# Row means of a residual moved from a GpSimd pass into a later bias, and a token sum made of row-pair additions

### What does this kernel compute?

```python
def _L0_attn_ref(x, W, b):
    x_tran = jnp.matmul(x, W) + b
    weights = jnp.einsum('bsd,btd->bst', x_tran, x)
    lw = _loc_weights(steps)                     # 1 / distance, 0 on the diagonal
    weights = jnp.exp(jnp.tanh(weights * lw)) * off_diag
    weights = weights / (jnp.sum(weights, axis=-1, keepdims=True) + EPS)
    return jnp.matmul(weights, x)

def _L0_ffn_ref(h, gate_w, w1, b1, w2, b2):
    router_logits = h.mean(axis=1) @ gate_w      # the mean over all tokens
    ...                                          # softmax, top 2 of 8 experts, weights combine
    for e in range(E):
        hmid = gelu(h @ w1[e] + b1[e])
        out = out + combine[:, e] * (hmid @ w2[e] + b2[e])
    return out

x = x + _layernorm(_L0_attn_ref(_layernorm(x), W, b))
x = x + _layernorm(_L0_ffn_ref(_layernorm(x), gate_w, w1, b1, w2, b2))
```

### What does the change do?

GpSimd no longer takes the row mean term off the residual of blocks 0 to 6. VectorE stores the term of each block in a new small tile, mkall, and subtracts it from nbias when the last normalisation of that block is set up, so that the addition of the normalised output takes it off. The raw residual is stored to DRAM when h of the block is ready; block 6 reaches xres by two transfers where GpSimd had written it. Block 7 keeps its subtraction on GpSimd. The token sum of h, before one reduction over the four tiles of a block (128x1024 to 128x256) and an addition of 128x256, is now two additions of 128x512 (one row pair each, one in step 14 and one in step 15 of a spread epilogue), into a sum of twice the width that the router's mean takes by two more pairs of products.

```diff
--- before.py
+++ after.py
@@ -126,6 +126,7 @@
         vsc = sb("vsc", [P, TB])
         dene = sb("dene", [P, TB])
         nbias = sb("nbias", [P, TB])
+        mkall = sb("mkall", [P, (NB - 1) * TB])
         vtmp = sb("vtmp", [P, 2, TB])
         meanT = sb("meanT", [P, KD])
         rc = sb("rc", [P, 16])
@@ -138,9 +139,10 @@
         accs = accx[:, 0:TB * (D + 1)].rearrange("p (t w) -> p t w", t=TB)
         ph, pl = (phl[:, :, part, 0:2 * IB] for part in range(2))
         gbias = [zbuf[:, u, 0:IB].bitcast(F16) for u in range(2)]
-        hsum, htot = (lw[:, LWA - (2 - n) * D:LWA - (1 - n) * D] for n in range(2))
+        hsum = lw[:, LWA - 2 * D:LWA]
         xtf = accx[:, 0:BLK]
         tsum = accx[:, TB * (D + 1):TB * (D + 1) + 4 * D]
+        htot = tsum[:, 0:D]
         spare = accx[:, AXW:AXT]
         ltoe = spare[:, 0:D].rearrange("p (r c) -> p r c", r=4)
         Wh, Wl = (spare[:, n * D:(n + 1) * D].bitcast(F16).rearrange("p (k n) -> p k n", k=KD) for n in (1, 2))
@@ -184,7 +186,7 @@
         mixed = sem("mixed")
         own_low = sem("own_low")
         m_half = sem("m_half")
-        mk_set = sem("mk_set")
+        shift_raw = sem("shift_raw")
         hbias_ok = sem("hbias_ok")
         h_ok = sem("h_ok")
         hhi_ok = sem("hhi_ok")
@@ -445,7 +447,7 @@
                                                part[:, i * D:(i + 1) * D]).then_inc(landed, 16)
             load_x_again(0)
             for b in range(NB - 2):
-                sp.wait_ge(x1_kept, b + 2)
+                sp.wait_ge(h_ok, TB * (b + 1))
                 sp.dma_start(x1keep[b], xs.rearrange("p t d -> p (t d)")).then_inc(x1_out, 16)
                 sp.wait_ge(x1_out, 16 * (b + 1))
                 load_x_again(b + 1)
@@ -456,6 +458,10 @@
             for b in range(NB - 2):
                 for h in range(2):
                     sp.dma_start(xres[:, TB * b + HP * h:TB * b + HP * h + HP, :], half_kept(b, h)).then_inc(xlast_in, 16)
+            sp.wait_ge(h_ok, TB * (NB - 1))
+            for h in range(2):
+                at = TB * (NB - 2) + HP * h
+                sp.dma_start(xres[:, at:at + HP, :], half_rows(NB - 2, h)).then_inc(xlast_in, 16)
             sp.wait_ge(epi_ok, NB - 1)
             h_transposes(NB - 2, ht_in)
 
@@ -513,7 +519,6 @@
                 pool.memset(vmat[:, :].rearrange("p (t w) -> p t w", w=VW)[:, :, c:c + 2], 1.0).then_inc(ones_col, 1)
             pool.memset(ones[:, :], 1.0).then_inc(consts, 1)
             pool.memset(tcol[:, :], 1.0 / S).then_inc(consts, 1)
-            pool.memset(mk[:, :], 0.0).then_inc(x1_kept, 1)
             pool.memset(nbias[:, :], 0.0).then_inc(ht_in, 1)
             pool.iota(rev[:, :], [[-1, E]], base=E, channel_multiplier=0,
                       allow_small_or_imprecise_dtypes=True).then_inc(consts, 1)
@@ -544,17 +549,10 @@
                     ln_x(2 * m + u, u)
             pool.wait_ge(vh_ok, NB)
 
-            def finish_x1(b):
-
-                if b < NB - 2:
-                    x1, src = xs, xs
-                elif b == NB - 2:
-                    x1 = bass.AP(xres, b * TB * D, [[NT * D, P], [D, HP], [HP * D, 2], [1, D]])
-                    src = xs.rearrange("p (q h) d -> p q h d", h=2)
-                else:
-                    x1, src = xblock(b), xblock(b)
-                less = bass.AP(mk, 0, [[TB, P], [1, TB], [0, D]]) if b != NB - 2 else bass.AP(mk, 0, [[TB, P], [2, HP], [1, 2], [0, D]])
-                pool.tensor_tensor(x1, src, less, ALU.subtract).then_inc(x1_kept, 1)
+            def finish_last():
+
+                x1 = xblock(NB - 1)
+                pool.tensor_tensor(x1, x1, bass.AP(mk, 0, [[TB, P], [1, TB], [0, D]]), ALU.subtract).then_inc(x1_kept, 1)
 
             def part_power(n, u, ts):
 
@@ -564,11 +562,6 @@
             for b in range(NB - 1):
                 for u in range(2):
                     power(NB + 2 * b + u, u)
-                pool.wait_ge(mk_set, b + 1)
-                pool.wait_ge(h_ok, TB * (b + 1))
-                if b == NB - 2:
-                    pool.wait_ge(pv_ok, NP * (NB - 1))
-                finish_x1(b)
             def tile_power(at, u, t):
 
                 part_power(3 * NB - 2 + at, u, slice(t, t + 1))
@@ -583,7 +576,7 @@
             pool.wait_ge(mk_ok, 1)
             pool.wait_ge(h_tile, TB - 1)
             pool.wait_ge(h_last, 1)
-            finish_x1(NB - 1)
+            finish_last()
 
             pool.wait_ge(route_ok, 1)
             ex = pool.value_load(eidx[0:1, 0:1], min_val=0, max_val=E - 1)
@@ -887,7 +880,8 @@
             for t in range(TB - 1):
                 pe.wait_ge(h_tile, t + 1)
                 if t == 0:
-                    mean_part(hsum, ones[:, 0:1], first=True)
+                    mean_part(hsum[:, 0:D], ones[:, 0:1], first=True)
+                    mean_part(hsum[:, D:2 * D], ones[:, 0:1])
                 mean_part(accs[:, t, 0:D], ones[:, 0:1])
             pe.transpose(acc[:, 2, 0:E * FT], b1rows[:, :], identf[0:E * FT, 0:E * FT]).then_inc(b1t_ok, 1)
             pe.wait_ge(z_ok, NB * NP)
@@ -1496,9 +1490,11 @@
                     done = counted(ve.scalar_tensor_tensor(out=xs[:, t], in0=rows(b)[:, t], scalar=kfac[:, t:t + 1],
                                                            in1=xs[:, t], op0=ALU.mult, op1=ALU.add))
                 if part != 0:
-                    ve.wait_ge(x1_kept, b + 1)
-                    ve.tensor_tensor(mk[:, :], mv[:, 0, :, 0], kfac[:, :], ALU.mult).then_inc(mk_set, 1)
                     ve.wait_ge(ec, done)
+                    order = [[1, HP], [HP, 2]] if b >= MB else [[2, HP], [1, 2]]
+                    counted(ve.tensor_tensor(bass.AP(mkall, b * TB, [[(NB - 1) * TB, P]] + order),
+                                             mv[:, 0, :, 0].rearrange("p (q r) -> p q r", r=2),
+                                             kfac[:, :].rearrange("p (q r) -> p q r", r=2), ALU.mult))
 
             def epi_x1_stats(b, part=None):
                 norm_stats(lambda t: xs[:, t], NB + 2 * b + 1, 1, part)
@@ -1511,15 +1507,16 @@
                 ve.scalar_tensor_tensor(out=hbias[:, :], in0=mv[:, 1, :, 0], scalar=-1.0, in1=rstd[:, 1, :],
                                         op0=ALU.mult, op1=ALU.mult).then_inc(hbias_ok, 1)
 
-            def epi_h_sum(b):
-                ve.wait_ge(h_ok, TB * (b + 1))
-                total = ve.tensor_reduce(hsum if b == 0 else htot, rows(b).rearrange("p t d -> p d t"), AX_X, ALU.add)
-                if b == 0:
-                    total.then_inc(hs_ok, 1)
-                else:
+            def epi_h_sum(b, part):
+
+                pair = rows(b)[:, HP * part:HP * part + HP]
+                total = hsum.rearrange("p (t d) -> p t d", t=HP)
+                ve.wait_ge(h_ok, TB * b + HP * part + HP)
+                if b > 0 and part == 0:
                     ve.wait_ge(hs_ok, b)
-                    ve.wait_ge(ec, counted(total))
-                    ve.tensor_tensor(hsum, hsum, htot, ALU.add).then_inc(hs_ok, 1)
+                    ve.wait_ge(ec, counted(ve.tensor_tensor(total, total, pair, ALU.add)))
+                elif part == 1:
+                    ve.tensor_tensor(total, total if b > 0 else rows(b)[:, 0:HP], pair, ALU.add).then_inc(hs_ok, 1)
 
             def epi_h_lo(b):
                 ve.wait_ge(hhi_ok, b + 1)
@@ -1550,7 +1547,8 @@
                 if jp == h_at - 1:
                     epi_h_bias(b)
                 if jp == sum_at:
-                    epi_h_sum(b)
+                    for part in range(2):
+                        epi_h_sum(b, part)
                 if jp == low_at:
                     epi_h_lo(b)
 
@@ -1572,8 +1570,8 @@
                     epi_x1_stats(b, jp - 10)
                 if jp == 12:
                     epi_h_bias(b)
-                if jp == 15:
-                    epi_h_sum(b)
+                if jp in (14, 15):
+                    epi_h_sum(b, jp - 14)
                 if jp == NP:
                     epi_h_lo(b)
 
@@ -1715,7 +1713,7 @@
                 late_split(jp - 1)
                 epilogue(NB - 2, jp)
             late_split(NP - 1)
-            ve.wait_ge(xlast_in, 16 + 32 * (NB - 2))
+            ve.wait_ge(xlast_in, 16 + 32 * (NB - 1))
 
 
             def part_stats(src, n, u, ts):
@@ -1919,7 +1916,10 @@
             def fin_shift(b):
                 ve.wait_ge(rstd_ok, PF + b + 1)
                 ve.scalar_tensor_tensor(out=nbias[:, :], in0=mv[:, 0, :, 0], scalar=-1.0, in1=rstd[:, 0, :],
-                                        op0=ALU.mult, op1=ALU.mult).then_inc(nbias_ok, 1)
+                                        op0=ALU.mult, op1=ALU.mult).then_inc(shift_raw, 1)
+                ve.wait_ge(shift_raw, b + 1)
+                ve.tensor_tensor(nbias[:, :], nbias[:, :], mkall[:, b * TB:(b + 1) * TB] if isinstance(b, int) else
+                                 mkall[:, bass.ds(b * TB, TB)], ALU.subtract).then_inc(nbias_ok, 1)
 
             def fin_add(b):
                 ve.wait_ge(fc, (TB + 1) * (b + 1))
```

(2 more changed lines are left out.)

### What did one profiled run look like?

How to read it: one execution, slowest core, us unless ns; L and a number is a source line. 1 busy time by engine, 2 the same in 40 slices (tenths; PEclk the granted TensorE clock), 3 DMA queues, 4 the chain that set the end, 5 groups by cost and what they waited for, 6 DMA issues and landing times.

```text
span 1037.5 us, 25600 instructions
## 1 busy us (share of the span) xinstructions
PE 1013.3 (98%) x9569; PEld 703.9 (68%) x9569; DVE 919.9 (89%) x1521; ACT 720.8 (69%) x844; POOL 104.5 (10%) x109
## 2 busy tenths in 40 slices
PE   8999999999999999999999999998999999999997
PEld 5666666667767767767767766675677777777765
DVE  8999799989899899999989998778998898898876
ACT  5665545688988988888888874535468668668642
POOL 2222001000100000000000000115600000000000
PEclk9999999999999999999999999999999999999999
DMA  8100001000010020020010015057100000000001
GB/s 305 51 0 0 1 1 41 20 2 0 18 43 1 0 61 0 0 61 0 1 53 8 0 46 158 6 163 172 46 2 21 8 13 20 0 20 20 0 21 41
DMA packets 44714, 36.96 MB, mean 36 GB/s; under 512 B 20544, under 2 KB 42880, under 8 KB 44288
## 3 DMA queue, kind: packets, MB, share of 16 engines
q1 hardware_dynamic: 43776, 36.16, 11.5%
q10 hardware_dynamic: 896, 0.30, 0.1%
HBM read 24.88 MB, written 7.37 MB: 31 GB/s over the span
## 4 chain that ended last, share of the span: by engine, by line
PE 79%; DVE 11%; ACT 7%; issue 2%; DMA 1%; POOL 0%; SPq 0%; ACTq 0%; DVEq 0%
PE sc L653 24%; PE sc L917 15%; PE acc L770 4%; PE acc L772 4%; PE acc L771 4%; PE acc L988 4%; PE acc L990 4%; PE acc L989 4%; PE acc L665 3%; PE acc L667 3%; PE acc L669 3%; DVE zbuf L1364 2%; PE sc L642 2%; ACT zbuf L1047 2%; ACT ebuf L1052 1%
## 5 line engine op out<-in xcount | busy, mean ns | idle before, releaser
L1047 ACT ACTIVATE zbuf<-zbuf 128x1024 f32<-128x1024 f32 x128 | 135.1, 1056 | 114.9 <-DVE zbuf L1364 114.6
L1364 DVE TENSOR_TENSOR zbuf<-sc,lw 128x1024 f32<-128x1024 f32 x128 | 156.3, 1221 | 41.2 <-PE sc L653 39.1
L653 PE MATMUL sc<-xtTh,xnTh 128*128 (+1 forms) x508 | 151.1, 379 | 1.1 <-ACT xnTh L1086 1.1
L653 PE MATMUL sc<-xtTh,xnTl 128*128 (+1 forms) x508 | 151.1, 379 | 0.0
L653 PE MATMUL sc<-xtTl,xnTh 128*128 (+1 forms) x508 | 151.1, 379 | 0.0
L917 PE MATMUL sc<-xtTh,vmat 128*128 (+1 forms) x512 | 141.5, 379 | 0.0
L1052 ACT ACTIVATE ebuf<-zbuf 128x1024 f32<-128x1024 f32 x128 | 135.3, 1057 | 4.7
L529 POOL TENSOR_TENSOR rstd<-vtmp,half 128x4 f32<-128x4 f32 x28 | 36.2, 1294 | 735.9 <-DVE vtmp L1327 408.7
L770 PE MATMUL acc<-vmat,phl 128*128 (+1 forms) x480 | 97.4, 221 | 5.3 <-ACT accx L1139 2.8
L1418 DVE SCALAR_TENSOR_TENSOR phl<-ebuf,zbuf 128x1024 f16<-128x1024 f32 x80 | 97.2, 1215 | 3.9 <-ACT zbuf L1113 3.9
L771 PE MATMUL acc<-vmat,phl 128*128 (+1 forms) x480 | 97.1, 219 | 0.0
(11 more groups left out here) (299 smaller groups left out, 2790.7 us busy)
## 6 DMA issues: line engine op xcount, KB each, us to landing
xres<-in_L_attn_x_dram SPq DMA_DIRECT2D x8, 512.0 KB, 7.2
xn_f<-in_L_attn_x_dram SPq DMA_DIRECT2D x14, 256.0 KB, 2.9
lw<-in_L_ffn_w_dram SPq DMA_DIRECT2D x14, 256.0 KB, 5.1
out_dram<-xres SPq DMA_DIRECT2D x7, 512.0 KB, 2.9
x1keep<-xn_f SPq DMA_DIRECT2D x6, 512.0 KB, 2.6
xres<-x1keep SPq DMA_DIRECT2D x12, 256.0 KB, 5.5
xnTh<-in_L_ffn_w_dram SPq DMA_DIRECT2D x8, 256.0 KB, 4.3
xnTl<-in_L_ffn_w_dram SPq DMA_DIRECT2D x8, 256.0 KB, 6.3
```

What stands on the lines that cost most here:

```text
L653: mm = pe.matmul(sc[:, u, s, :], tr(jm, h, k, (2 * u + s) * P, P), tr(im, b, k, 0, IB), start=(i == 0 and k == 0), stop=(i == 2 and k == K ...
L1047: act.activation(zbuf[:, u], zbuf[:, u], ACT.Tanh).then_inc(tanh_ok, 1)
L1364: ve.tensor_tensor(zbuf[:, u].rearrange("p (s c) -> p s c", s=2), sc[:, u], lwpair(b, jp), ALU.mult).then_inc(z_ok, 1)
```

### How long did it take before?

| what | value |
|---|---|
| time, median of 3 runs | 1038.68 us (1038.6 to 1039.59) |
| the profiled execution: its time, and its span | 1039.34 us, 1037.5 us |
| granted TensorE clock over the span | 0.998 |
| busy over the span | TensorE 98%, VectorE 89%, ScalarE 69%, GpSimd 10% |
| busy from 300 to 400 us (attention) | TensorE 97.89, VectorE 93.36, ScalarE 87.95, GpSimd 4.12 us |
| busy from 800 to 900 us (feed-forward) | TensorE 100.00, VectorE 90.05, ScalarE 69.20, GpSimd 5.74 us |
| chain that ended last, by engine | TensorE 79%, VectorE 11%, ScalarE 7% |
| L1430, 80 instructions on VectorE | shortest 424, median 425, longest 2156 ns |
| L557, 8 instructions on GpSimd | 1893 to 2100 ns |
| VectorE's idle time before L1364 at 361.06 us | 0.95 us, ended by TensorE |

### What did the forecast say?

The prediction took TensorE to bound the kernel, with idle time at block ends to win: 1038.7 - 10.0 + 0.5 gives 1029.2 us, put at 1029.5 because some waits may stay; range 1027.8 to 1033.5 us.

### What happened to the run time?

Change in run time: -1.2%.

The changed kernel takes 1025.85 us (median of 4 runs, 1025.64 to 1026.42) against 1038.64 us for the kernel before (4 runs). The ratio is 0.9876, with a 95% interval from 0.9859 to 0.9893: 12.8 us faster. The profiled execution has a span of 1023.9 us, 13.6 us less than the one before. The profiled execution before took 1039.34 us, 0.7 us more than the median, so the two traces differ by 0.8 us more than the medians do.

The account below looks back on a forecast made before the run.

Parts of the forecast that it names:

- VectorE was late in the last step of a block: At five attention block ends: VectorE's late chain holds TensorE; the change makes it 3.3 us shorter.
- the loss of TensorE, sized by the table of waits: Five block ends, 220 to 630 us: TensorE idles 10.0 us in all, about 2.0 each; nearly all should go.
- a deduction for waits that might stay: Block ends: part of the "issue" and drain waits may stay, so 1029.5 us was named instead of 1029.2.
- The wait for the drain: Block ends: TensorE's 2.8 us wait for ScalarE's drain goes too, since tanh and exp start on VectorE's product.
- VectorE stands still while GpSimd's pass runs: Block end: a VectorE instruction takes 2.00 us, median 0.42, seemingly standing still until GpSimd's subtraction ends; 1.6 us lost.
- The old sum in the last step: Block end: reduction and addition, 2.4 us of VectorE's chain, give way to one addition of 0.7 us.
- idle time in the step before: Step before a block's last: the other addition goes there, where VectorE had 0.95 us idle.
- The costs on the other side: Feed-forward bias instruction, block 6's two transfers, two more pairs of small products: together under 0.5 us.
- The rival that VectorE's shorter chain would only wait longer: Block ends: waits belong to ScalarE and drain order; later transfer or bias costs 2 us, giving 1040.7; chance slower 0.02.

### Why the prediction had the cause right and the size too small

**The main cause of the measured outcome.** VectorE was late in the last step of a block, and TensorE stood still for it at five block ends. The change makes VectorE's work in that step 3.3 us shorter: 1.6 us because GpSimd's subtraction of 128x1024 no longer makes a VectorE instruction stand still (2.00 us before, 0.42 after), 1.7 us because one addition of 0.69 us stands where a reduction of 1.95 and an addition of 0.43 were. With GpSimd's pass gone alone the kernel took 1030.5 us, with the new sum alone 1029.5, with both 1025.85, before 1038.6. The two overlap, since a block end can give back no more than TensorE lost there, 2.6 us at four ends and 2.3 at the last. In the traces five ends give 12.85 us of lead of the 13.33 at the end of attention.

**The step that failed: the loss of TensorE, sized by the table of waits.** The prediction took the idle time that the trace gives TensorE at the block ends, 4.7 us behind VectorE, 2.8 behind ScalarE's drain and 2.5 behind "issue", 10.0 us or 2.0 us per block end, as all that could be won. The ends gave 12.85 us. The kernel landed at 1025.85 us, below the stated range of 1027.8 to 1033.5. The difference lies in how a gap in a pipelined stream is recorded. One stall of the kernel before, TensorE's timeline (start us, us of one):

```profile
371.79 0.22 PE L771 MATMUL acc<-xres,phl 128*128 128x128 f16 x1
371.85 0.22 PE L772 MATMUL acc<-xres,phl 128*128 128x128 f16 x1
373.00 0.23 PE L770 MATMUL acc<-xres,phl 128*128 128x128 f16 x1 [0.94 <-DVE phl L1433]
373.06 0.22 PE L771 MATMUL acc<-xres,phl 128*128 128x128 f16 x1
```

In the running stream these matmuls start 0.06 us apart though each is shown as 0.22 us long. At the stall the next one starts 373.00 - 371.85 = 1.15 us later, so the stream lost 1.09 us. The trace counts as idle only what comes behind the 0.22 us of the last matmul, 0.94 us. The missing 0.16 us is the length of a matmul less its share of the stream, and it is lost in every stall. Taken from start to start, the kernel before lost 12.7 us in 15 stalls between 210 and 630 us: 10.3 us of recorded idle time (the 10.0 and one wait of 0.3 for the drain, which the prediction left out) and 15 x 0.16 = 2.4. The changed kernel has no such stall there. With the 12.7 us in place of the 10.0, and with the 0.5 us that the prediction charged for costs, the same sum gives 1026.5 us; without that charge it gives 1026.0. Of the 3.6 us between the 1029.5 us that were named and the 1025.85 measured, 2.7 are thus this loss, 0.5 the costs and 0.3 a deduction for waits that might stay. The Trainium skill, "TensorE: Matmul & The Clock Gate", section "Single matmul latency", gives the length of one bf16 matmul at full clock as (398 + N)/2.4 ns, N being the columns, and so a constant part of 398/2.4 = 166 ns. The trace, with float16, agrees with 0.22 us for 128 columns spaced by 0.06. The ends of matmuls are modelled in these profiles, so this is a weak check; the loss counted from start to start does not rest on it.

**The wait for the drain.** The prediction said that TensorE's wait for ScalarE's drain of the accumulators goes too, because tanh and exp ahead of the drain start on VectorE's product. The wait did go: its 2.8 us at four ends are still whole with GpSimd's pass gone alone and with the new sum alone, and are gone with both. So it hangs on VectorE's chain; that it does so by way of tanh and exp fits, but was not tested by itself. The deduction of 0.3 us for waits that might stay was not needed.

**VectorE stands still while GpSimd's pass runs.** The prediction read this from one instruction of 2.00 us whose median is 0.42. Right, and shown by adding a pass of the same size on data that nothing reads and nothing waits for: VectorE's instruction took 2.00 us again at each of the three ends with the pass, and the kernel took 1027.9 instead of 1025.85 us. At each of the 13 ends of blocks 2 to 6 with a pass, in three kernels, VectorE's instruction ended 0.28 us behind GpSimd's. The Trainium skill, "SBUF — State Buffer", section "Who interferes with whom", says that a VectorE instruction with two SBUF inputs contends with a GpSimd instruction that reads SBUF, that the ports they share are an exclusive lock, and that the order of issue decides which of them blocks. The rows agree: the VectorE instruction that stood still has two SBUF inputs and began behind GpSimd's. That it is a port and not something else was not measured.

**The old sum in the last step.** The prediction charged the chain 2.4 us for the reduction of the old token sum and its addition and 0.7 us for the one addition that replaces them in the last step. Right: the row-pair additions took 0.69 us each. The prediction let the other addition use idle time in the step before; with both additions in the last step the kernel took 1025.5 us, the same within the spread of the runs, so this shift was worth nothing here.

**The costs on the other side.** The prediction took 0.5 us for the extra bias instruction, block 6's two transfers and the wider sum. In the feed-forward stage they cost nothing: the bias instruction takes 0.17 us in each block, and the lead of TensorE's products over the kernel before stands at 13.7 us from its second block to its last. Around the router the lead grew by 0.3 us, and this is the sum of a gain and a loss. TensorE's recorded waits behind 630 us before and 620 us after fell from 3.9 to 2.0 us, the largest of them, for VectorE's split of the expert weights, from 1.6 to 0.2. On the other side TensorE ran longer at the lower of its two clock levels, 1.2 instead of 2.4 GHz, in the router: before, the granted clock fell to 0.50 behind waits of 1.1 and 0.7 us and stayed there for 3.4 us, with TensorE busy in all of 706.10 to 709.40 us before it rose; after, it fell in the second of two waits of 0.6 and 0.7 us and stayed there for 6.8 us. If TensorE's work filled these stretches, the longer one cost (6.8 - 3.4) / 2 = 1.7 us more, an estimate from these rows. What the wider sum and block 6's transfers cost there by themselves was not measured. The rival that VectorE's shorter chain would only wait longer did not hold: VectorE's waits for TensorE before the weighing grew from 39.1 to 45.6 us in all, while the kernel became 12.8 us shorter.

### What carries over to other kernels?

Size a stall of a pipelined engine from the start of the last instruction ahead of it to the start of the next, less the normal spacing, and not by the recorded idle time: here that was 2.6 instead of 2.0 us per block end, and a stall of 0.17 us showed no gap at all. An engine that is 10% busy can hold the bottleneck's feeder: look in the feeder's rows for instructions much longer than their median and see which GpSimd instruction overlaps them. Where two parts of a change shorten the same late chain, their savings do not add: the sum ends where the chain is no longer late.

### What did the runs show of the hardware?

The contention goes both ways. GpSimd's pass of 128x1024 took 1.89 us where no VectorE instruction ran as it began. Where VectorE's combination of two SBUF tiles (128x1024, float32 to float16) still ran for 0.35, 0.39, 0.49 and 0.84 us, the pass took 2.10, 2.14, 2.24 and 2.59 us, so it ended 1.75 us behind that instruction each time. The two took turns: the pass behind the one VectorE instruction, the next VectorE instruction behind the pass. A VectorE cast with one SBUF input was held too: at the end of block 1 of the kernel before, the pass ran from 167.73 to 169.62 us and a cast of 128x1024 from float32 to float16 that began at 168.59 took 1.58 us, where the median of its kind is 0.68. A reduction over the outer of two dimensions, 128x1024 to 128x256 in float32, took 1.95 us on VectorE, while an addition that also reads 1024 elements per partition (two times 512) took 0.69.
